# The projection's second half run inside the first product's steps, with kept A sums and spread Y loads

## What was changed

The units run in another order (`ORDER`: Y's quadrant (1,1) before (0,1)). Sixteen units run ahead of the products, as all 32 did; the other sixteen run two to a step in the first product's eight steps, one at a step's start and one at its middle. In PSUM the transposes have one bank in place of two, the projection three in place of four, and the products four of their own. x has three input buffers of its own in place of two in Y's place, and the raw buffers of A are four in place of five. The square root of unit i + 3 stands after the evictions of unit i on ScalarE, and the statistics have two buffers.

In the first hop each sum of two A panels is stored to DRAM (40 tiles of 512 KB, issued by ScalarE); hops two and three load that tile in place of the two panels, and GpSimd makes no sum there. A raw buffer that held a sum is loaded again only when its store has landed. The halves of Y's quadrants are loaded at different steps.

```diff
+ORDER = [*range(NB), *range(NB + QB, 2 * NB), *range(NB, NB + QB)]
...
-RAW = 5
+RAW = 4
+XIN = 3
...
+def loads(t):
+
+    return len(terms(t)[0]) if t < NP * QB else 1
...
+    if n == 0:
+        return {2: [8], 7: [9, 10, 11, 12, 13]}.get(s, [])
...
+        a_sums = nc.dram_tensor("a_sums", [len(PAIRED) * QB, P, LK], F32, kind="Internal").ap()
...
+        x_in = sb("x_in", [P, XIN, W])
...
-        x_norm = u_blocks[:, HOME[1][1, 0], 6:8, :]
-        x_in = u_blocks[:, HOME[1][0, 0], 6:8, :]
+        x_norm = x_res
...
-        ps_turn = [pb(f"ps_turn{v}", [P, W]) for v in range(2)]
-        ps_proj = [pb(f"ps_proj{b}", [P, TERMS * C]) for b in range(HB)]
-        ps_hop = [pb(f"ps_hop{i}", [P, W]) for i in range(2)] + ps_turn
+        ht_hi = [r_ring[:, 9 + v, 0, :] for v in range(2)]
+        ht_lo = [r_ring[:, 9 + v, 1, :] for v in range(2)]
+        v_hi = r_ring[:, 11, 0, :]
+        v_lo = r_ring[:, 11, 1, :]
+
+        ps_turn = pb("ps_turn", [P, W])
+        ps_proj = [pb(f"ps_proj{i}", [P, TERMS * C]) for i in range(3)]
+        ps_hop = [pb(f"ps_hop{i}", [P, W]) for i in range(4)]
...
             def load_a(t):
                 used = terms(t)[0]
-                for i, (q, c) in enumerate(used):
+                s = t % QB
+                for i in range(loads(t)):
                     k = raw_before(t) + i
                     if k >= RAW:
-                        user = next(s for s in range(t + 1) if raw_before(s + 1) > k - RAW)
+                        user = next(j for j in range(t + 1) if raw_before(j + 1) > k - RAW)
                         sp.wait_ge(a_ready, user + 1)
-                    s = t % QB
-                    sp.dma_start(a_raw[:, k % RAW, :], adj[(2 * q + c) * QB + s, :, :]
-                                 ).then_inc(a_landed[k % RAW], 16)
-
-            def load_y(hop, q):
-
-                for half in range(2):
-                    if hop == 0:
-                        for v in range(2):
-                            sp.wait_ge(y_stored[v], 16 * QB * (q[1] + 1))
-                    if hop == 0 and q != (0, 1) and half == 1:
-                        sp.wait_ge(turned, UNITS)
-                    if hop == 0 and q == (1, 1):
-                        for v in range(2):
-                            sp.wait_ge(u_moved[v], 16 * NB)
-                    if q == (0, 1):
-                        sp.wait_ge(r_ready, QB * (NP * hop + LAST_READ[1, 0] + 1))
-                    elif hop:
-                        old = {(1, 0): (1, 1), (0, 0): (0, 0), (1, 1): (0, 1)}[q]
-                        sp.wait_ge(r_ready, QB * (NP * (hop - 1) + LAST_READ[old] + 1))
-                    rows = slice(4 * half, 4 * half + 4)
-                    sp.dma_start(u_blocks[:, HOME[hop + 1][q], rows, :].rearrange("p b w -> p (b w)"),
-                                 spill[HOPS - 1 - hop, q[1], q[0], :, 4 * half * W:4 * (half + 1) * W]
-                                 ).then_inc(y_landed[q][half], 16)
+                        if loads(user) == 2 and raw_before(user) == k - RAW:
+                            sp.wait_ge(sum_kept[k % RAW], 16 * kept_before(user + 1, k % RAW))
+                    if loads(t) == len(used):
+                        q, c = used[i]
+                        tile = adj[(2 * q + c) * QB + s, :, :]
+                    else:
+                        if t == NP * QB:
+                            for slot in range(RAW):
+                                sp.wait_ge(sum_kept[slot], 16 * kept_before(t, slot))
+                        tile = a_sums[PAIRED.index(t // QB % NP) * QB + s, :, :]
+                    sp.dma_start(a_raw[:, k % RAW, :], tile).then_inc(a_landed[k % RAW], 16)
+
+            def load_y(hop, q, half):
+
+                if hop == 0:
+                    for v in range(2):
+                        sp.wait_ge(y_stored[v], 16 * QB * (q[1] + 1))
+                if hop == 0 and q == (1, 1):
+                    for v in range(2):
+                        sp.wait_ge(u_moved[v], 16 * NB)
+                if q == (0, 1):
+                    sp.wait_ge(r_ready, QB * (NP * hop + LAST_READ[1, 0] + 1))
+                elif hop:
+                    old = {(1, 0): (1, 1), (0, 0): (0, 0), (1, 1): (0, 1)}[q]
+                    sp.wait_ge(r_ready, QB * (NP * (hop - 1) + LAST_READ[old] + 1))
+                rows = slice(4 * half, 4 * half + 4)
+                sp.dma_start(u_blocks[:, HOME[hop + 1][q], rows, :].rearrange("p b w -> p (b w)"),
+                             spill[HOPS - 1 - hop, q[1], q[0], :, 4 * half * W:4 * (half + 1) * W]
+                             ).then_inc(y_landed[q][half], 16)
...
+            load_x(2)
             for t in range(3):
                 load_a(t)
-            for u in range(2, UNITS):
-                load_x(u)
-            load_y(0, (1, 0))
-            load_y(0, (0, 0))
-            load_y(0, (1, 1))
+            for i in range(3, NB + 5):
+                load_x(i)
+            load_y(0, (1, 0), 0)
+            load_y(0, (0, 0), 0)
 
             for t in range(STEPS):
                 n, s = divmod(t, QB)
                 hop, r = divmod(n, NP)
+                for i in (NB + 5 + 2 * t, NB + 6 + 2 * t):
+                    if i < UNITS:
+                        load_x(i)
                 if t + 3 < STEPS:
                     load_a(t + 3)
-                if s == 1:
-                    if r == LAST_READ[1, 0]:
-                        load_y(hop, (0, 1))
-                    if hop + 1 < HOPS and r == LAST_READ[1, 1]:
-                        load_y(hop + 1, (1, 0))
-                    if hop + 1 < HOPS and r == NP - 1:
-                        load_y(hop + 1, (0, 0))
-                        load_y(hop + 1, (1, 1))
+                if t == 1:
+                    load_y(0, (1, 0), 1)
+                    load_y(0, (0, 0), 1)
+                if t in (7, 8):
+                    load_y(0, (1, 1), t - 7)
+                if r == LAST_READ[1, 0] and s in (1, 4):
+                    load_y(hop, (0, 1), s // 4)
+                if hop + 1 < HOPS and r == LAST_READ[1, 1] and s in (1, 4):
+                    load_y(hop + 1, (1, 0), s // 4)
+                if hop + 1 < HOPS and r == NP - 1 and s in (1, 3):
+                    load_y(hop + 1, (0, 0), s // 3)
+                if hop + 1 < HOPS and r == NP - 1 and s in (5, 7):
+                    load_y(hop + 1, (1, 1), s // 7)
...
             def sum_left(t):
-                used, sign = terms(t)[:2]
-                if len(used) == 1:
+                if loads(t) == 1:
                     return
+                sign = terms(t)[1]
...
+            for i in range(NB):
+                store_unit(i)
+                if i >= 9:
+                    sum_right(i - 9)
             for t in range(STEPS):
                 if t + 2 < STEPS:
                     sum_left(t + 2)
+                for i in (NB + 2 * t, NB + 2 * t + 1):
+                    if i < UNITS:
+                        store_unit(i)
+                    if i == NB:
+                        sum_right(7)
...
+            def turn(i):
+                pe.wait_ge(norm_ready, i + 1)
+                if i:
+                    pe.wait_ge(ht_ready, i)
                 for b in range(HB):
-                    last = nc.tensor.transpose(ps_turn[u % 2][:, b * P:(b + 1) * P],
-                                               x_norm[:, u % 2, b * C:(b + 1) * C], ident[:])
+                    last = nc.tensor.transpose(ps_turn[:, b * P:(b + 1) * P],
+                                               x_norm[:, i % 2, b * C:(b + 1) * C], ident[:])
                 last.then_inc(turned, 1)
 
-            def project(u):
-                pe.wait_ge(ht_ready, u + 1)
+            def project(i):
+                pe.wait_ge(ht_ready, i + 1)
                 for b in range(HB):
                     cols = slice(b * P, (b + 1) * P)
-                    if u:
-                        pe.wait_ge(y_ready, HB * (u - 1) + b + 1)
-                    hi, lo = ht_hi[u % 2][:, cols], ht_lo[u % 2][:, cols]
-                    nc.tensor.matmul(ps_proj[b][:], hi, v_lo, start=True, stop=False)
-                    nc.tensor.matmul(ps_proj[b][:], hi, v_hi, start=False, stop=False)
-                    nc.tensor.matmul(ps_proj[b][:], lo, v_hi, start=False, stop=True).then_inc(projected, 1)
+                    m = HB * i + b
+                    if m >= 3:
+                        pe.wait_ge(y_ready, m - 2)
+                    bank = ps_proj[m % 3]
+                    hi, lo = ht_hi[i % 2][:, cols], ht_lo[i % 2][:, cols]
+                    nc.tensor.matmul(bank[:], hi, v_lo, start=True, stop=False)
+                    nc.tensor.matmul(bank[:], hi, v_hi, start=False, stop=False)
+                    nc.tensor.matmul(bank[:], lo, v_hi, start=False, stop=True).then_inc(projected, 1)
+
+            def iteration(i):
+                if i < UNITS:
+                    if i + 1 < UNITS:
+                        turn(i + 1)
+                    project(i)
...
```

(222 more changed lines are left out.)

4 lines of the change are left out of this document (removed).

## The computation

```python
h = jnp.maximum(_layernorm(x, axis=-1), 0.0)
X[k] = adj^(k+1) @ h                       # k = 0, 1, 2, for both adjacencies (here the same one)
x_all = concatenate([h, X(adj), X(adj)])   # 7 parts
y = einsum('bnik,iok->bno', x_all, weight)
return x + y
```

## Baseline

| What | Value |
|---|---|
| median of 3 runs | 1116.91 us |
| profiled execution: its time / its span | 1117.15 us / 1115.3 us |
| busy in the span: PE, DVE, ACT, POOL | 1042.4, 779.4, 364.4, 607.7 us |
| granted TensorE clock, mean | 0.983 |
| HBM read / written | 193.40 / 33.55 MB |
| POOL sums of A (L331) | 120, mean 2.687 us |
| A panels loaded (512 KB each) | 288 |
| bn_aggr (L523) and reciprocal (L528), 0 to 164 us | 12.2 and 5.4 us busy |
| moves of Y_3 (256 KB) / spills of the other terms (768 KB) | 32 / 32 |

### Profiler output for the unedited kernel

The page is one execution under the profiler, slowest core; times in us unless marked ns, Lnnn a source line. Parts: engine busy times, 40 slices in busy tenths (PEclk is TensorE's granted clock), DMA queues, the critical chain, the costliest instruction groups (busy, mean ns, idle before and its releaser), DMA issues.

```text
span 1115.3 us, 12602 instructions
## 1 busy us (share of the span) xinstructions
PE 1042.4 (93%) x4544; PEld 848.7 (76%) x4544; DVE 779.4 (70%) x1074; ACT 364.4 (33%) x531; POOL 607.7 (54%) x343
## 2 busy tenths in 40 slices
PE   5887759999999999799999999998999999999998
PEld 4665538888878888688888778886788887788887
DVE  6778824688957866457897677664877788587663
ACT  5665642322323322233232232331323232233221
POOL 1334410378945634512787548475955786776342
PEclk9999979999999999899999999999899999999999
DMA  6897786454565455633555655558454665866463
GB/s 236 311 321 267 261 336 227 151 189 175 203 263 190 151 190 195 256 113 113 189 191 192 255 191 191 190 187 317 179 202 173 233 217 187 298 222 222 146 216 124
DMA packets 68174, 236.17 MB, mean 212 GB/s; under 512 B 7568, under 2 KB 7568, under 8 KB 65040
## 3 DMA queue, kind: packets, MB, share of 16 engines
q1 hardware_dynamic: 54288, 193.42, 48.5%
q0 software_dynamic: 9216, 33.56, 7.9%
q10 hardware_dynamic: 4608, 8.39, 2.0%
HBM read 193.40 MB, written 33.55 MB: 203 GB/s over the span
## 4 chain that ended last, share of the span: by engine, by line
PE 55%; DMA 13%; DVE 12%; POOL 7%; issue 6%; ACT 5%; SPq 1%; POOLq 0%; ACTq 0%; DVEq 0%
PE ps_hop L410 9%; DMA a_raw<-panels 9%; PE ps_hop L411 9%; PE ps_hop L412 9%; PE ps_turn L410 9%; PE ps_turn L412 9%; PE ps_turn L411 9%; DVE a_lo L547 6%; DMA y_spill<-u_blocks 4%; POOL r_sum L344 3%; POOL a_raw L331 3%; ACT u_blocks L447 3%; ACT a_hi L458 2%; DVE r_ring L552 2%; DVE u_blocks L569 2%
## 5 line engine op out<-in xcount | busy, mean ns | idle before, releaser
L331 POOL TENSOR_TENSOR a_raw<-a_raw 128x1024 f32<-128x1024 f32 x120 | 322.3, 2687 | 274.8 <-DMA a_raw<-panels 274.6
L547 DVE TENSOR_TENSOR a_lo<-a_raw,a_hi 128x1024 fp32r<-128x1024 f32 x168 | 284.0, 1691 | 195.2 <-ACT a_hi L458 194.9
L458 ACT ACTIVATE a_hi<-a_raw 128x1024 fp32r<-128x1024 f32 x168 | 178.3, 1062 | 640.2 <-PE ps_turn L412 223.3
L410 PE MATMUL ps_hop<-r_ring,a_hi 128*128 128x512 f32 x672 | 265.2, 395 | 26.1 <-DVE a_lo L547 26.1
L410 PE MATMUL ps_turn<-r_ring,a_hi 128*128 128x512 f32 x672 | 262.4, 390 | 4.7 <-DVE a_lo L547 4.6
L411 PE MATMUL ps_hop<-r_ring,a_hi 128*128 128x512 f32 x672 | 264.4, 393 | 0.0
L412 PE MATMUL ps_hop<-r_ring,a_lo 128*128 128x512 f32 x672 | 264.0, 393 | 0.0
L411 PE MATMUL ps_turn<-r_ring,a_hi 128*128 128x512 f32 x672 | 261.5, 389 | 0.0
L412 PE MATMUL ps_turn<-r_ring,a_lo 128*128 128x512 f32 x672 | 261.5, 389 | 0.0
L344 POOL TENSOR_TENSOR r_sum<-u_blocks 128x512 f32<-128x512 f32 x120 | 196.7, 1649 | 89.3 <-DVE r_ring L552 89.2
L552 DVE TENSOR_TENSOR r_ring<-r_sum,r_ring 128x512 fp32r<-128x512 f32 x120 | 174.2, 1464 | 1.9 <-ACT r_ring L471 1.9
(11 more groups left out here) (31 smaller groups left out, 571.5 us busy)
## 6 DMA issues: line engine op xcount, KB each, us to landing
a_raw<-panels SPq DMA_DIRECT2D x288, 512.0 KB, 4.1
y_spill<-u_blocks POOLq DMA_DIRECT2D x32, 768.0 KB, 4.9
u_blocks<-y_spill SPq DMA_DIRECT2D x24, 1024.0 KB, 7.5
u_blocks<-x_units SPq DMA_DIRECT2D x32, 256.0 KB, 3.1
u_blocks<-u_blocks POOLq DMA_DIRECT2D x32, 256.0 KB, 3.2
x_res<-x_units SPq DMA_DIRECT2D x32, 256.0 KB, 3.9
out<-u_blocks ACTq DMA_DIRECT2D x32, 256.0 KB, 2.4
u_blocks<-weight SPq DMA_DIRECT2D x1, 448.0 KB, 3.5
```

The lines of the kernel that those rows point to most:

```text
L331: nc.gpsimd.tensor_tensor(first, first, second, ALU.add if sign > 0 else ALU.subtract).then_inc(a_summed, 1)
L410: nc.tensor.matmul(bank[:], hi, u_lo, start=jb == 0, stop=False)
L458: nc.scalar.activation(a_hi[:, t % 2, :], a_raw[:, raw_slot(t, 0), :], ACT.Copy).then_inc(a_hi_ready, 1)
L547: nc.vector.tensor_tensor(a_lo[:, t % 2, :], a_raw[:, raw_slot(t, 0), :], a_hi[:, t % 2, :].bitcast(F32), ALU.subtract).then_inc(a_ready, 1)
```

## On the chip

The edit cost 0.71% of the run time.

The changed kernel takes 1125.53 us (median; 1122.9 to 1131.74), the kernel before 1120.04 us in the same comparison; the ratio is 1.0071 (95% interval 1.0052 to 1.009). It is slower by 0.7%, where a gain of 2.6% was forecast. The profiled execution has a span of 1127.2 us (before 1115.3) and a mean granted clock of 0.983, as before.

What follows compares the result with a forecast made beforehand. Nothing was taken as full in the projection at the start; TensorE bound the products. Savings of 21 and 14 us less some 6 us gave net about 29 us: likeliest 1088 us, range 1066 to 1113.

Steps and rivals of the forecast that it cites:

- the first product would end 21 us earlier: Hop one's start: sixteen units end near 85 us, then eight 13 us steps; product ends near 189 us, before about 210.
- hops two and three would give 14 us back: Hops two and three: fewer GpSimd sums and loads, Y in pieces; 14 of TensorE's 26.1 us waits for A's low part return.
- the cost term: Hop one's 40 paired steps: four raw buffers, held until a sum's store has landed, may cost some 6 us.
- strongest way to the other side: Hop one: a pair's load, sum, split and store outlast two steps; 0.8 us more per paired step, 32 us, near 1119 us.

## Review

### Why the prediction was wrong

The main cause of the measured outcome is the hold of a raw buffer by its store. In the first hop a buffer with a sum of two panels of A may be loaded again only when its store to DRAM has landed, and the loop store 5.9 us, issue 0.33, load 5.6, sum 2.4 comes round in about 14.5 us for two steps, where TensorE needs 10.9. Products 2 to 5 of the first hop (32 steps, all with summed panels) took 225.1 us in place of 177.1. With as many stores of the same size taken from a buffer that no load waits for, they took 185.8 us and the kernel 1085.24 us, 0.9705 of the kernel before; the changed kernel is at 1.0071. By these ratios the hold costs 3.7%, about 41 us of 1120, more than the 33 us that the change gains without it. In the profiled executions it is 49.8 us (products 2 to 7 in 323.9 against 274.1 us); the one without the hold is that kernel's fastest.

Point by point:

- The forecast that the first product would end 21 us earlier, since half of the projection runs beside its steps: right. It ended 19.7 us earlier, at 190.8 us in place of 210.5. The steps with two units in them took 12.9 us each (103.0 over eight), where 13 was estimated.
- The forecast that hops two and three would give 14 us back: right in kind, too small. They gave 21.0 us (598.4 us in place of 619.4), and nearly all comes from the kept sums: without them, with the Y loads still in pieces, those hops took 616.8 us; with the kept sums put alone into the kernel before, 598.4. TensorE's idle time there was 13.6 us, near the 14, and all of it came back; the other 7.4 us are busy time, since the same matmuls ran at a mean granted clock of 0.99 before and 1.00 after (these hops before: length, busy us and instructions of PE, PEld, DVE, ACT, POOL, granted clock, DMA share, GB/s):

```profile
483.03:1102.45 619.42, 605.81 (x2647) 498.00 (x2646) 443.26 (x407) 176.32 (x216) 384.33 (x185) 0.99 0.56 200
```

- The step that failed is the cost term, that four raw buffers held until a sum's store has landed "may cost hop one's 40 paired steps some 6 us". It measured 51.4 us (48.0 in products 2 to 5, 3.4 in the last two); by the kernel with stores from another buffer, 49.8 us is the hold's. The term was a guess put on a loop that was not summed. The profile's page of the kernel before had the parts, 2.7 us for a sum and these landing times:

```profile
a_raw<-panels SPq DMA_DIRECT2D x288, 512.0 KB, 4.1
y_spill<-u_blocks POOLq DMA_DIRECT2D x32, 768.0 KB, 4.9
out<-u_blocks ACTq DMA_DIRECT2D x32, 256.0 KB, 2.4
```

  From the two stores 3.7 us is an estimate for one of 512 KB, and 3.7 + 4.1 + 2.7 is 10.5 of the 10.9 us of two steps before the issue. That sum would have shown a loop without slack. It would not have given its price: store and load took 2.2 and 1.5 us longer once the loop ran.
- The prediction's strongest way to the other side named this mechanism (a pair's load, sum, split and store last longer than two steps), at 0.8 us a paired step and 1119 us. It was the right one and too mild: products 2 to 5 lost 1.5 us a step (48.0 over 32). Its sum does not close either: 32 us in place of the 6 gives 1114 us.
- Why the loop is longer than that estimate: with the hold a store runs beside the other pair's load (one store starts at 257.23 us, a load of the other pair at 255.86). In the first hop (210 to 410 us) the stores landed in 5.9 us and the loads in 5.2; with the stores not held, 3.5 and 4.7. DMA moved 229 GB/s in that stretch with the hold and 260 without, so it was not at its limit. That running side by side is what makes them longer is argued from this; no run isolates it. The Trainium skill's page "DMA: Bandwidth & Descriptors", section "Issuing engines are not separate DMA queues", says that transfers issued from several engines run on the same 16 DMA engines and interleave; these stores, issued from ScalarE, and the loads, issued from SyncE, fit it by those landing times.
- The length of the store decides, and the wait alone does not: with the hold kept and the store cut to 64 KB (2.8 us to land) products 2 to 5 took 190.8 us and the kernel 1079.81 us; with 256 KB (4.0 us) 196.7 us and 1096.35 us.
- Four buffers in place of five are not the main cause: with no store at all four buffers ran products 2 to 5 in 189.1 us. A fifth softens the loop: the kernel before with the kept sums and their hold in five buffers took 192.9 us there, and 1117.52 us in all, the same as without them. By the code only one of a pair's two loads then waits for a store, and the stores landed in 3.5 us.

What stays open: with nothing held, products 2 to 5 still take 9 to 12 us more than before (185.8 and 189.1 against 177.1). TensorE is idle 6.8 and 9.3 us in them, where it was idle 1.9 before. Four buffers or the Y loads' new places may be the reason; no run parts the two. That stores without a hold are free is not settled either: in the profiled executions they cost nothing, by the medians some 7 us.

### What to carry to other kernels

Before a buffer gets a second reader, above all a store, add up its whole loop (load, work, store until landed, issue, load again), with landing times from the trace at the traffic that will be there, and compare it with the number of steps that the buffers cover; sum it even when the store looks off the critical path. Stores from a buffer outside the loading loop cost nothing here in the profiled executions and some 7 us by the medians, and held stores of 64 KB next to nothing, where the held ones of 512 KB cost 41 us. The run with such a buffer stored other values: to keep the sums so, they would first have to be written to that buffer, which no run priced.
A stage's gain can be right to the microsecond (19.7 of 21) and the kernel still slower: the term to size most carefully is the one that touches a ring with no slack.

### What the runs showed of the hardware that was not expected

- TensorE's granted clock fell with its waits in the first hop. Products 2 to 5 after the change and before (length, busy us and instructions of PE, PEld, DVE, ACT, POOL, then granted clock, DMA share, GB/s):

```profile
190.83:415.93 225.10, 187.94 (x768) 147.79 (x767) 102.39 (x125) 52.76 (x66) 106.56 (x54) 0.95 0.69 237
210.51:387.62 177.11, 175.17 (x769) 143.84 (x768) 142.71 (x121) 52.11 (x64) 122.77 (x54) 1.00 0.55 198
```

  Of the 48.0 us lost, 35.2 are idle time and 12.8 are longer busy time for the same matmuls, at a clock of 0.95 in place of 1.00. Three stretches of 5 us after the change show it closer:

```profile
225.00:230.00 5.00, 3.90 (x18) 2.89 (x16) 0.00 (x0) 0.43 (x1) 2.90 (x2) 1.00 0.51 186
230.00:235.00 5.00, 2.97 (x7) 2.42 (x8) 3.02 (x4) 1.26 (x2) 2.84 (x2) 0.64 0.56 217
235.00:240.00 5.00, 5.00 (x16) 3.91 (x16) 2.42 (x3) 1.06 (x1) 0.24 (x1) 0.68 0.83 293
```

  TensorE is busy 3.90 and 2.97 us of the first two, and the mean granted clock is 1.00 in the first, then 0.64 and 0.68, a mix of its two levels of 1.2 and 2.4 GHz; in the third it is busy all 5 us and gets through 16 matmuls, where later, at full clock, 882 in 200 us are 22 in 5. So a wait cost more than its length.
- A store of 64, 256 and 512 KB under the hold landed in 2.8, 4.0 and 5.9 us (medians). From the first two, 1.2 us for 192 KB, an estimate of the part that does not shrink is 2.4 us. The Trainium skill's page "DMA: Bandwidth & Descriptors", section "Anatomy of one DMA — SWDGE (gpsimd) path", gives about 2.0 us for it on GpSimd's path; these stores were issued by ScalarE, and come near it.
- VectorE's two-input instructions got shorter where GpSimd did less. With 80 sums fewer on GpSimd (and 80 loads fewer), the low split of the summed right side (128 x 512) went from 1464 to 774 ns on the mean and VectorE's busy time from 779.4 to 620.3 us, with as many instructions. With the sums made again in the later hops, and all else as changed, VectorE was busy 386.35 us from 520 to 1070 us of the span, and 306.90 us after the change. The loads are not the likelier reason: in products 2 to 5 of the first hop, with GpSimd busy 115 us either way, VectorE was busy 122.63 us where the stores from another buffer brought DMA to 292 GB/s, and 130.43 us at 202 GB/s with no kept sums. How much of the later hops' 21.0 us came by this was not told apart.
